# One-hots by chunk with contiguous columns, values stored twice, zero products ahead of the transposes: a graph layer with a 64-expert layer on one core

**Profiler page.** How to read it: one execution, slowest core, us unless ns; L and a number is a source line. 1 busy time by engine, 2 the same in 40 slices (tenths; PEclk the granted TensorE clock), 3 DMA queues, 4 the chain that set the end, 5 groups by cost and what they waited for, 6 DMA issues and landing times.

```text
span 265.9 us, 4470 instructions
## 1 busy us (share of the span) xinstructions
PE 231.4 (87%) x1694; PEld 156.1 (59%) x1695; DVE 97.3 (37%) x267; ACT 44.4 (17%) x97; POOL 33.9 (13%) x61
## 2 busy tenths in 40 slices
PE   5879999996987999678999999999997788689691
PEld 1658698883666989645556665555545345345250
DVE  1965525304347827612233333332224112112112
ACT  2023000103033240001222112211222022021010
POOL 8100000006010000273221111111110000000000
PEclk9985568865899897999999999999999799799797
DMA  5999999700035024359999999999999999999503
GB/s 134 302 409 407 410 409 407 288 2 0 0 109 206 4 99 160 102 147 321 367 383 410 410 407 411 409 418 409 410 410 409 409 407 410 416 411 408 207 1 99
DMA packets 21595, 76.70 MB, mean 288 GB/s; under 512 B 2340, under 2 KB 3054, under 8 KB 21573
## 3 DMA queue, kind: packets, MB, share of 16 engines
q1 hardware_dynamic: 20304, 73.26, 70.5%
q0 software_dynamic: 816, 2.23, 3.0%
q10 hardware_dynamic: 452, 0.90, 1.1%
HBM read 75.08 MB, written 1.30 MB: 287 GB/s over the span
## 4 chain that ended last, share of the span: by engine, by line
PE 56%; DMA 15%; SPq 13%; DVE 8%; issue 3%; ACT 3%; ACTq 0%; DVEq 0%; POOLq 0%
DMA w_ring<-in_L_ffn_W 13%; PE banks L1026 11%; PE banks L1218 8%; PE banks L1189 8%; PE banks L1208 6%; SPq L355 5%; PE banks L1085 5%; SPq L352 5%; PE banks L1039 3%; PE banks L1196 2%; PE banks L1201 2%; PE banks L1045 2%; PE banks L978 1%; SPq L384 1%; DMA xn_or_hT<-xf_rows,idx 1%
## 5 line engine op out<-in xcount | busy, mean ns | idle before, releaser
L1218 PE MATMUL banks<-adjacency,windows 128*125 128x256 f32 x170 | 46.1, 405 | 0.7 <-ACT adjacency L592 0.7
L1218 PEld LDWEIGHTS banks<-adjacency,windows 128*125 128x125 f32 x170 | 30.9, 198 | 20.2 <-issue 16.9
L897 DVE COPY edge_rows<-banks 128x512 f32<-128x512 f32 x17 | 11.8, 691 | 81.8 <-PE banks L1189 81.8
L1189 PE MATMUL banks<-w_ring,onehot_sources 128*32 128x512 f32 x224 | 28.5, 627 | 8.8 <-DMA w_ring<-in_L_ffn_W 8.3
L1026 PE MATMUL banks<-onehot_sources 125*128 125x60 bf16 x240 | 29.4, 296 | 3.2 <-issue 3.2
L1026 PEld LDWEIGHTS banks<-onehot_sources 125*128 125x128 bf16 x240 | 27.4, 147 | 7.4 <-issue 7.3
L479 POOL DMA_INDIRECT xn_or_hT<-xf_rows,idx x17 | 18.2, 1071 | 88.7 <-PE banks L1182 52.5
L1208 PE MATMUL banks<-w_ring,edge_rows 128*32 128x256 f32 x448 | 27.1, 382 | 0.7 <-ACT edge_rows L588 0.7
L588 ACT ACTIVATE edge_rows<-nT_xw 128x512 f32<-128x512 f32 x17 | 10.7, 632 | 80.7 <-DVE nT_xw L891 80.7
L1208 PEld LDWEIGHTS banks<-w_ring,edge_rows 128*32 128x32 f32 x448 | 13.3, 109 | 12.4 <-issue 5.0
L1189 PEld LDWEIGHTS banks<-w_ring,onehot_sources 128*32 128x32 f32 x224 | 6.9, 111 | 21.0 <-DMA w_ring<-in_L_ffn_W 10.7
(11 more groups left out here) (201 smaller groups left out, 248.7 us busy)
## 6 DMA issues: line engine op xcount, KB each, us to landing
w_ring<-in_L_ffn_W SPq DMA_DIRECT2D x52, 1024.0 KB, 17.9
w_ring<-in_L_ffn_W SPq DMA_DIRECT2D x8, 512.0 KB, 12.6
adjacency<-in_L_ffn_W SPq DMA_DIRECT2D x3, 1024.0 KB, 16.0
onehot_sources<-in_L_ffn_W SPq DMA_DIRECT2D x3, 1024.0 KB, 19.1
gnn_parameters<-in_L_ffn_W SPq DMA_DIRECT2D x3, 1024.0 KB, 15.6
nT_xw<-in_L_ffn_W SPq DMA_DIRECT2D x3, 1024.0 KB, 18.2
xf_rows<-xn_or_hT SPq DMA_DIRECT2D x1, 640.0 KB
xs<-in_x ACTq DMA_DIRECT2D x1, 560.0 KB
```

Source lines behind the costliest of these rows:

```text
L897: dve.tensor_copy(hn[:, par, :], ps[1][:, 0:HID]).then_inc(s_hnc, 1)
L1189: ins = mm(ps[1][rows, 0:HID], xgT[:, par, k, rows], w1e(slot, h)[:, k * HID:(k + 1) * HID], start=(k == 0), stop=(k == 1))
L1218: ins = mm(total(t), pick[:, par, t, :], ys[:, par, :], start=(isinstance(c, int) and c == 0 and t % 2 == 0), stop=False, skip_group_check ...
```

**Starting point.**

| what | value |
|---|---|
| time, median of 3 (lowest, highest) | 267.73 us (267.31, 267.91) |
| profiled execution: its own time, its span | 267.63 us, 265.9 us |
| busy: TensorE, VectorE, ScalarE, GpSimd | 231.4, 97.3, 44.4, 33.9 us |
| granted TensorE clock, mean | 0.892 |
| memory traffic, mean over the span | 288 GB/s |
| traffic in slices 22 to 37 of 40 | 407 to 418 GB/s |
| first product of the adjacency (L1026) starts | 15.81 us |
| copy of the adjacency out of PSUM starts (L548) | 60.64 us |
| first expert product (L1189) starts | 116.25 us |

**Reference program.**

```python
x = x + gnn(layernorm(x), src, dst, edge_weight, ...)      # x: 625 x 256, 10000 edges
#   agg = segment_sum(edge_weight[:, None] * h[src], dst);  out = agg + (1 + eps) * h
#   batchnorm(out @ W1 + b1), then batchnorm(that @ W2 + b2)
x = x + moe(layernorm(x), Wr, br, W1, b1, W2, b2)
#   logits = h @ Wr + br; top 2 of 64 experts, softmax gates
#   out += gate_e * (relu(h @ W1[e] + b1[e]) @ W2[e] + b2[e])   # 256 -> 512 -> 256, fp32
```

**Modification.** The one-hots are stored with the chunk ahead of the columns (`[EP, BATCH, 128]` instead of `[EP, 128, BATCH]`), so that each product reads contiguous columns. The values that a one-hot is compared with, or multiplied by, are stored twice in a row, and the comparison runs over pairs. The products with the three weight parts become three instructions. The slot one-hots are treated alike, the low one in two halves with a signal each. The numbered tiles `iota_q`, `iota_n` and `iota_m` go; `iota_c` serves all. The source indices are cast by VectorE instead of ScalarE, ScalarE has a small square root near the start, the two warming products of the opening go, and the clearing zero products are put ahead of the transposes of the edge fields.

```diff
-        (LO_e, Qw) = [([EP, 2, 128, BATCH], BF16), ([EP, 2, PARTS, COLS, BATCH], BF16)]
+        (LO_e, Qw) = [([EP, 2, BATCH, 128], BF16), ([EP, 2, PARTS, BATCH * COLS], BF16)]
...
+            act.wait_ge(s_zero, 1)
+            act.activation(warm[:, :], zero[0:1, 0:1], ACT.Sqrt)
             act.wait_ge(s_ed, 48)
...
-            act.activation(e_f[:, 0, :], e_src[:, :], ACT.Copy).then_inc(s_sf, 1)
...
             link(dve.tensor_reduce(lowest, e_dst[:, :], AX.X, ALU.min))
+            dve.tensor_copy(srcf, e_src[:, :])
...
-            dve.wait_ge(s_sf, 1)
...
+            link(dve.tensor_copy(eW[:, 0, :, :], w.unsqueeze(2).to_broadcast(twice)))
...
+            def numbers(count):
+                return iota_c[0:EP, 0:count].rearrange("p (c two) -> p c two", two=2).unsqueeze(1).to_broadcast(
+                    [EP, BATCH, count // 2, 2])
+            def spread(pairs, count):
+                return pairs.unsqueeze(2).to_broadcast([EP, BATCH, count // 2, 2])
+            def cells(t):
+                return t.rearrange("p (b c two) -> p b c two", b=BATCH, two=2)
             def onehots(it, cols, buf):
...
-                dve.tensor_tensor(Q[:, buf, :, :], iota_q[0:EP, :, :], EF[:, 1, cols].unsqueeze(1).to_broadcast(shape),
+                dve.tensor_tensor(cells(Q[:, buf, :]), numbers(COLS), spread(EF[:, 1, cols, :], COLS),
                                   ALU.is_equal).then_inc(s_dh, 1)
...
-                dve.tensor_tensor(LO_e[:, buf, :, :], iota_n[0:EP, :, :], EF[:, 0, cols].unsqueeze(1).to_broadcast(shape),
-                                  ALU.is_equal)
+                dve.tensor_tensor(LO_e[:, buf, :, :].rearrange("p b (c two) -> p b c two", two=2), numbers(128),
+                                  spread(EF[:, 0, cols, :], 128), ALU.is_equal)
                 dve.wait_ge(s_dh, it + 1)
-                dve.tensor_tensor(Qw[:, buf, :, :, :], Q[:, buf, :, :].unsqueeze(1).to_broadcast(shape),
-                                  eW[:, :, cols].unsqueeze(2).to_broadcast(shape), ALU.mult).then_inc(s_oh, 1)
+                for k in range(PARTS):
+                    ins = dve.tensor_tensor(cells(Qw[:, buf, k, :]), cells(Q[:, buf, :]),
+                                            spread(eW[:, k, cols, :], COLS), ALU.mult)
+                ins.then_inc(s_oh, 1)
...
+            for half in range(2):
+                some = slice(half * NT, (half + 1) * NT)
+                dve.tensor_tensor(paired(LO[:, some, :]), slot_numbers(128, NT), choice_values(lhf[:, 0, some, :], 128, NT),
+                                  ALU.is_equal).then_inc(s_lh, 1)
...
+            pe.wait_ge(s_zero, 1)
+            for b in range(LAST - 1):
+                clear(b)
             pe.wait_ge(s_cst, 1)
-            for _ in range(WARM[0]):
-                mm(ps[0], idt[:, :], idt[:, :].unsqueeze(1).to_broadcast([128, 4, 128]), start=True, stop=True)
             pe.wait_ge(s_ed, 48)
             pe.wait_ge(s_ef, 1)
...
-                        ins = mm(banks[:, bass.ds(place, COLS)], LO_e[:, buf, :, j], Qw[:, buf, k, :, j],
+                        ins = mm(banks[:, bass.ds(place, COLS)], LO_e[:, buf, j, :], Qw[:, buf, k, j * COLS:(j + 1) * COLS],
...
-                ins = mm(ps[2][:, 0:ALL_UNITS], LO[:, :, m], HIt[:, :, m], start=(m == 0), stop=(m == TOPK * NT - 1))
+                if m % NT == 0:
+                    pe.wait_ge(s_lh, m // NT + 1)
+                ins = mm(ps[2][:, 0:ALL_UNITS], LO[:, m, :], HIt[:, m, :], start=(m == 0), stop=(m == TOPK * NT - 1))
...
-                ins = mm(ps[4][:, 0:PARTS * ALL_UNITS], LO[:, :, m], HIg[:, :, :, m],
+                ins = mm(ps[4][:, 0:PARTS * ALL_UNITS], LO[:, m, :], HIg[:, :, m, :],
```

More of the change, by code:

```diff
@@ L108, in gnn_moe @@
         n64 = sb("n64", [NP, EXPERTS])
-        tok = sb("tok", [NP, TOPK * NT], FP16)
+        tok = sb("tok", [NP, TOPK * NT, 2], FP16)
+        warm = sb("warm", [1, 1])
         bi = sb("bi", [1, BLOCKS])
@@ L140, in gnn_moe @@
         lohi = sb("lohi", [NP, 2, TOPK * NT], U32)
-        lhf = sb("lhf", [NP, 2, TOPK * NT], FP16)
+        lhf = sb("lhf", [NP, 2, TOPK * NT, 2], FP16)
         idx = sb("idx", [128, ALL_UNITS], U32)
@@ L146, in gnn_moe @@
         over_tok = sb("over_tok", [128, 2])
-        gate_p = sb("gate_p", [NP, PARTS, TOPK * NT], BF16)
+        gate_p = sb("gate_p", [NP, PARTS, TOPK * NT, 2], BF16)
         gate_r = sb("gate_r", [NP, TOPK * NT])
@@ L159, in gnn_moe @@
         (LO_e, Qw), (w1_9, xgT) = region("onehot_sources", 2560, [
-            [([EP, 2, 128, BATCH], BF16), ([EP, 2, PARTS, COLS, BATCH], BF16)],
+            [([EP, 2, BATCH, 128], BF16), ([EP, 2, PARTS, BATCH * COLS], BF16)],
             [([128, 2, 2 * HID], FP32), ([128, 2, 2, 128], FP32)]])
-        (Q, iota_n, iota_q), (iota_m, HIg), (pick,) = region("windows", 2 * NODES + 30, [
-            [([EP, 2, COLS, BATCH], BF16), ([128, 128, BATCH], FP16), ([128, COLS, BATCH], FP16)],
-            [([128, 128, TOPK * NT], FP16), ([NP, PARTS, ALL_UNITS, TOPK * NT], BF16)],
+        (Q,), (HIg,), (pick,) = region("windows", 2 * NODES + 30, [
+            [([EP, 2, BATCH * COLS], BF16)],
+            [([NP, PARTS, TOPK * NT, ALL_UNITS], BF16)],
             [([128, 2, NT, NP], FP32)]])
@@ L172, in gnn_moe @@
             [([1, BLOCKS // 4, EXPERTS], FP32)]])
-        (w1g, w2g, fb1s, EF, eC, eW, eR), (w2_8,) = region("gnn_parameters", 8 * D, [
-            [([128, 2, D], FP32), ([128, 2, D], FP32), ([EXPERTS, HID], FP32), ([EP, 2, EROWS], FP16),
-             ([EP, EROWS], FP32), ([EP, PARTS, EROWS], BF16), ([EP, EROWS], FP32)],
+        (w1g, w2g, fb1s, EF, eC, eW), (w2_8,) = region("gnn_parameters", 8 * D, [
+            [([128, 2, D], FP32), ([128, 2, D], FP32), ([EXPERTS, HID], FP32), ([EP, 2, EROWS, 2], FP16),
+             ([EP, EROWS], FP32), ([EP, PARTS, EROWS, 2], BF16)],
             [([128, 2, 4 * D], FP32)]])
@@ L182, in gnn_moe @@
             [([NP, TOPK, NT, EXPERTS], FP32), ([NP, NT, EXPERTS], FP32),
-             ([NP, 128, TOPK * NT], FP16), ([NP, ALL_UNITS, TOPK * NT], FP16),
-             ([NP, ALL_UNITS, TOPK * NT], FP16)],
+             ([NP, TOPK * NT, 128], FP16), ([NP, TOPK * NT, ALL_UNITS], FP16),
+             ([NP, TOPK * NT, ALL_UNITS], FP16)],
             [([128, 2, 4, 128], FP32), ([128, 2, HID], FP32), ([128, NODES + 1], FP16)]])
@@ L224, in gnn_moe @@
         s_ed = sem("edges_loaded")
-        s_sf = sem("sources_cast")
         s_zero = sem("zeros_made")
@@ L246, in gnn_moe @@
         s_xna = sem("normed_by_act")
-        s_im = sem("slot_numbers_made")
         s_sel = sem("unit_selector_made")
@@ L370, in _ @@
             load_w2(OWN)
-            sp.wait_ge(s_lh, 1)
+            sp.wait_ge(s_lh, 2)
             load_w2(OWN + 1)
@@ L432, in _ @@
                       allow_small_or_imprecise_dtypes=True)
-            pool.iota(iota_q[:, :, :], pattern=[[1, COLS], [0, BATCH]], base=0, channel_multiplier=0,
-                      allow_small_or_imprecise_dtypes=True)
-            pool.iota(iota_n[:, :, :], pattern=[[1, 128], [0, BATCH]], base=0, channel_multiplier=0,
+            pool.iota(iota_c[:, :], pattern=[[1, 128]], base=0, channel_multiplier=0,
                       allow_small_or_imprecise_dtypes=True).then_inc(s_cst, 1)
@@ L441, in _ @@
             pool.tensor_scalar(identE[:, :], ident[:, :], epsb[:, 0:1], None, ALU.mult).then_inc(s_cst, 1)
-            pool.iota(iota_c[:, :], pattern=[[1, 128]], base=0, channel_multiplier=0,
-                      allow_small_or_imprecise_dtypes=True)
             def more_constants():
@@ L455, in more_constants @@
                           allow_small_or_imprecise_dtypes=True)
-                pool.iota(tok[:, :], pattern=[[0, TOPK], [1, NT]], base=1, channel_multiplier=NT,
+                pool.iota(tok[:, :, :], pattern=[[0, TOPK], [1, NT], [0, 2]], base=1, channel_multiplier=NT,
                           allow_small_or_imprecise_dtypes=True)
@@ L463, in _ @@
             more_constants()
-            pool.wait_ge(s_adj, 1)
-            pool.iota(iota_m[:, :, :], pattern=[[1, 128], [0, TOPK * NT]], base=0, channel_multiplier=0,
-                      allow_small_or_imprecise_dtypes=True).then_inc(s_im, 1)
             def select(c):
@@ L688, in _, with part @@
             w = ps[7][0:EP, 2 * EROWS:3 * EROWS]
[L689 to L693, removed]
+            twice = [EP, EROWS, 2]
+            def part(k):
+                return eW[:, k, :, 0]
+            link(dve.tensor_copy(eW[:, 0, :, :], w.unsqueeze(2).to_broadcast(twice)))
+            for f in range(2):
+                dve.tensor_copy(EF[:, f, :, :], ps[7][0:EP, f * EROWS:(f + 1) * EROWS].unsqueeze(2).to_broadcast(twice))
+            link(dve.tensor_tensor(eC[:, :], w, part(0), ALU.subtract))
+            link(dve.tensor_copy(eW[:, 1, :, :], eC[:, :].unsqueeze(2).to_broadcast(twice)))
+            link(dve.tensor_tensor(eW[:, 2, :, :], eC[:, :].unsqueeze(2).to_broadcast(twice), eW[:, 1, :, :], ALU.subtract))
```

(78 more changed lines are left out.)

**Outcome.** The edit saved 2.7% of the run time.

| | before | after |
|---|---|---|
| time, median (lowest to highest) | 267.82 us (267.31 to 268.69), 4 runs | 260.53 us (259.41 to 262.24), 4 runs |
| profiled execution: its time, its span | 267.63 us, 265.9 us | 262.24 us, 260.5 us |
| TensorE busy, mean granted clock | 231.4 us, 0.892 | 211.0 us, 0.936 |
| first product of the adjacency | 15.81 us | 14.68 us |
| start of the fifth batch, of the tenth | 32.05, 56.56 us | 30.64, 50.92 us |

The ratio of the times is 0.973, with a 95% interval of 0.9671 to 0.979. The profiled execution of the changed kernel is its slowest of four, so its stages are compared by their starts.

The account below looks back on a forecast made before the run. The prediction took TensorE's strided moving reads to bound the adjacency, and the weight stream to bound the rest from 116 us. It summed 267.7 - 6.2 (products) - 2.7 (opening) - 0.4 (slot table) = 258.4 us, predicting 258.5, range 252 to 264.8.

Parts of the forecast that it names:

- Strided moving reads set the pace of the products: Adjacency products on TensorE: strided moving columns are the limit; contiguous ones bring a product from 121 to about 95 ns.
- After the change TensorE's products still pace the batches: Adjacency, ten batches about 4.1 us apart: TensorE paces them, and VectorE at about 2.4 us a batch stays under it.
- the pace of the instruction stream: Adjacency, milder miss: the instruction stream with its register addresses sets the pace, only the opening gains, 264.6 us; no own chance.
- The term of 6.2 us for the batches: Adjacency batches: 240 products, each 26 ns shorter with contiguous columns, save 6.2 us.
- The opening gains 2.7 us: Ahead of the first batch: shorter wait for ScalarE and zero products out of the way, 2.7 us together, not 4.4.
- VectorE keeps its rate in pairs: VectorE's one-hots in the adjacency: adjacent pairs of 16-bit values keep the rate, about 2.4 us a batch.
- The feared 4.5 us: Adjacency, strongest rival: pairs cost VectorE its doubled rate, 4.5 us a batch, about 269 us; chance of slower 0.05.
- The slot table gains 0.4 us: Slot table: it starts after half of the low one-hot, saving about 0.4 us.
- What is saved before the weight stream comes off the end nearly in full: Before the first expert product at 116 us: time saved there should shorten the whole nearly in full.

**Why the prediction came near, and which of its steps failed.**

The forecast was 258.5 us, faster; measured were 260.53 us. The main cause of the gain is the moving operand, now contiguous: with it alone put back to a stride of eight values the kernel took 264.13 us, and 24 products took 2.77 us in place of 1.40. It accounts for about 3.6 of the 7.3 us. Of the rest, 1.1 us is the earlier first batch, 0.4 us the slot table, and 1.2 us the batches with both operands strided (44.83 us from the first batch to the copy out of PSUM) against those with the moving one alone (43.67 us); about 1 us is not placed. The main cause of the gain being no larger is TensorE's instruction stream, which loads eight column offsets into registers ahead of each batch: with constants in their place as well, the kernel took 241.66 us.

- **Strided moving reads set the pace of the products: right, with the size too small.** The prediction put a contiguous product at 95 ns. Measured: 121 ns before, 58 ns in one batch of the changed kernel (1.40 us for 24) and 48 ns in another (1.14 us), 35 ns with constant offsets (0.84 us). With the loaded operand alone strided a product took 70 ns, and the whole lost nothing (260.29 us). The Trainium skill, SBUF — State Buffer, section Door 1: The DMA port swizzle, says that SBUF has lines of 16 bytes and that each access which crosses to a new line pays; eight bf16 values are 16 bytes, so each column of the old layout opened one. With that the trace agrees, and where the page counts a stride of up to eight bf16 values as free, the 2.77 against 1.40 us decide: eight is not. No run here tried another stride, so that the line of 16 bytes is the reason is not shown.
- **After the change TensorE's products still pace the batches: wrong.** This is the step that failed. Products got shorter by 1.5 us a batch and more, but the batch period of the first five went from 4.06 to 3.99 us. Between two batches TensorE's instruction stream loads eight column offsets into registers, one load of 0.61 us and sixteen register instructions, 2.9 us together (15.5 to 18.4 us ahead of the second batch, whose products start at 18.58). With constants in their place the first batch started at 12.16 us in place of 14.68 and the second 2.06 us after it in place of 3.90. While the products took 2.9 us this ran behind them, nearly hidden: with constant offsets in the kernel before, its period fell only from 4.06 to 3.6 us. It became the limit as soon as they were short. VectorE, which the profile's chain of waits names for the same idle time, is not the cause of it: with 1.0 us more of its work in each batch the batches kept their 4.0 us. The prediction named the pace of the instruction stream only as a rival for 264.6 us, in which the opening alone would gain; it is a floor of about 4.0 us a batch, above which the later batches, 4.6 to 5.3 us before with fp32 products in between, still had time to give: they came down to 3.9 to 4.2. The Trainium skill, Perfetto Trace Analysis, section Sequencer Loop, says that an engine's sequencer pushes engine instructions into a queue and executes control instructions itself, in microcode. The trace agrees: TensorE's weight loads stood idle for 20.7 us in all ahead of the ten batches, with nothing but "issue" to wait for.
- **The term of 6.2 us for the batches: its value was met, by other parts.** From the first batch to the copy out of PSUM the changed kernel is 6.26 us faster (44.83 against 38.57 us). Of this 0.28 us came in the first four periods, 4.23 us in the next five, and 1.75 us in the last batch and its tail. The prediction took an even saving on 240 products, 0.62 us a batch. That 6.26 and 6.2 agree is luck: the products saved more than twice what was forecast for them, and the instruction stream took the surplus back.
- **The opening gains 2.7 us: too large by 1.6.** The first batch starts 1.13 us earlier. The six clearing zero products were not on the way: with them behind the transposes again the first batch starts at 14.66 us and the kernel took 260.33 us. The way runs through VectorE's flags and then the register loads; from the end of the flags to the first batch are 3.36 us before (12.45 to 15.81) and 3.32 after (11.36 to 14.68). The transposes of the edge fields did come 1.66 us earlier, with the cast on VectorE and the 2.04 us wait for ScalarE gone, and the longer chain of doubled copies and split products gave 0.6 us back.
- **VectorE keeps its rate in pairs: right.** A comparison of 1024 elements takes 683 ns in both layouts. A batch's one-hots take 1.97 us from start to end, under the 2.4 us forecast. The feared 4.5 us did not appear, and 1.0 us more of VectorE in each batch left the period at 4.0 us.
- **The slot table gains 0.4 us: right.** From the first slot one-hot to the first gather of rows are 3.38 us before and 2.95 after.
- **What is saved before the weight stream comes off the end nearly in full: right but for the clock.** With constant offsets in the changed kernel the copy of the adjacency started 18.85 us earlier and the whole took 18.9 us less; in the kernel before, 6.52 us at that copy became 4.2 us of the whole. For the change itself, in the profiled execution 7.39 us at the copy of the adjacency had become 5.67 at the first expert product and 4.31 at the end of the first 16. The code between was all but the same. The granted clock was not; windows of TensorE for the router's stage and the first expert products, before and then after (window, length, busy, clock, DMA share, GB/s):

```profile
91.90:99.30 7.40, 6.95 (x49) 1.00 0.21 89
...
116.25:118.21 1.96, 1.92 (x16) 1.00 0.24 67
```

```profile
84.20:93.60 9.40, 9.20 (x46) 0.65 0.17 70
...
110.58:113.90 3.32, 3.30 (x16) 0.56 0.31 85
```

That is 2.0 and 1.4 us, in this one execution. With the zero products put back, where this part of the code is the same, the router's stage ran at 0.99 in 7.00 us and the first expert products again slowly, at 0.53 in 3.65 us; with VectorE's weight products made twice it was the other way round, 0.94 us for most groups of four router products in place of 0.55, and 1.92 us for the first expert products. So the clock of these two stages differs between traces of nearly the same kernel. Each kernel was traced once, so whether it also differs between executions of one kernel, and how much of the spread from 259.41 to 262.24 us is its doing, is not shown.

The change and the constant offsets depend on each other. The change alone: 7.3 us. Constant offsets alone, in the kernel before: 4.2 us. Both: 26.2 us, against 11.5 for their sum.

**What to carry to other kernels.**

Before shortening an engine's work, ask what the same engine's instruction stream does meanwhile: register loads and address arithmetic hide behind long products and become the pace when these shrink, so shorten or batch both together. A wait that the profile names "issue", or gives to an engine whose result belongs to a later turn of the loop, is a sign; check which turn's data each step makes before believing the chain. Keep the operand that streams through TensorE contiguous first: its stride cost about 1.4 us for 24 products here, that of the loaded one 0.3 to 0.6 us.

**What was not expected of the hardware.**

The granted clock in the profile's rows does not tell the whole pace of short products. At a granted clock of 1.00 throughout, 24 contiguous products took 1.40 us in one batch and 1.14 us in another of the same execution, and 0.84 us in the kernel with constant offsets from its third batch on. There the zero products of 510 columns shortened too, from 1.03 us for two to 0.59 us:

```profile
17.93 0.59 PE L1068 MATMUL banks<-windows_and_nodes 128*128 128x510 bf16 x2
20.09 0.85 PE L1049 MATMUL banks<-onehot_sources 125*128 125x60 bf16 x24 [1.57 <-DVE onehot_sources L715]
```

The zero products of 510 columns show two paces. A second one beside the first adds 0.42 us (1.03 against 0.61) in some stretches and 0.21 us (0.59 against 0.38) in others, which is about 1.2 and 2.4 columns a nanosecond, the two levels of the clock. With the six clearing zero products put back behind the transposes the second batch took 1.39 us, and its two zero products 1.03 us, in rows whose granted clock is 0.50. So the batches of 1.40 us went at the pace of the lower level, although their rows say 1.00. The contiguous products follow this pace; the strided ones took 2.9 us in the kernel before beside zero products of either pace (1.03 us for two, 0.40 us for one), so there the strided read was the limit at both levels.

The 1.09 to 1.14 us in the changed kernel and the 0.84 us with constant offsets both stand beside zero products of 0.38 us, so what parts these two is something else that came with the constants. What decides between the two paces was not tried. Idle time ahead of a batch alone does not: the first five batches of the changed kernel (1.40 us) followed 1.65 to 2.30 us of it and the sixth (1.38 us) none, but the last four (1.09 to 1.14 us) followed 1.42 to 1.76 us. Part of the 18.9 us that the constant offsets gave may come through the pace, beside the loads themselves, and the runs do not part the two.
